# Three norms folded into their predecessors, expert weights moved into a shared tile, and one more unit of lag

**Profiler page.** One profiled execution on the slowest core, in us unless ns is written; L12 is line 12 of the kernel. 1 busy time (PEld: TensorE's weight loads), 2 busy tenths in 40 slices (PEclk: granted clock), 3 DMA queues, 4 the chain that ended last, 5 costly groups with the idle time before them and its releaser, 6 DMA issues. The chain is left out here.

```text
span 770.9 us, 15968 instructions
## 1 busy us (share of the span) xinstructions
PE 664.5 (86%) x6133; PEld 383.0 (50%) x6133; DVE 472.6 (61%) x1153; ACT 351.3 (46%) x842; POOL 128.3 (17%) x241
## 2 busy tenths in 40 slices
PE   4679998889998768999998686779787999999996
PEld 1345665467675634343443352477335555555552
DVE  3978954346565324366466433675457889989993
ACT  4557875224655533222221323400373676666662
POOL 0223342001221201100000000082011222122210
PEclk9868999899999988999999857789998999999997
DMA  7920000000000020698100000000200001101100
GB/s 229 304 110 1 2 2 1 1 1 1 1 1 0 1 82 1 226 250 190 49 1 0 1 1 1 1 1 13 97 7 22 25 23 30 30 22 39 30 17 14
DMA packets 9356, 35.27 MB, mean 46 GB/s; under 512 B 2617, under 2 KB 3769, under 8 KB 8513
## 3 DMA queue, kind: packets, MB, share of 16 engines
q1 hardware_dynamic: 8098, 30.03, 13.2%
q0 software_dynamic: 1184, 4.23, 1.8%
HBM read 29.76 MB, written 0.56 MB: 39 GB/s over the span
## 5 line engine op out<-in xcount | busy, mean ns | idle before, releaser
L1843 POOL COPY vblk<-e5d_v 32x128 f32<-32x128 f32 x128 | 37.3, 292 | 180.9 <-ACT e5d_v L2096 128.1
L1213 ACT ACTIVATE f2b_sil<-f2b_g_ps 128x512 f32<-128x512 f32 x44 | 26.3, 597 | 87.0 <-PE f2b_u_ps L1191 87.0
L1258 DVE TENSOR_TENSOR f2b_hid<-f2b_sil,f2b_u_ps 128x512 f32<-128x512 f32 x44 | 30.2, 687 | 50.3 <-ACT f2b_sil L1213 50.3
L1205 PE MATMUL f2b_y_ps<-f2b_hid,f_w 128*128 128x512 f32 x88 | 45.1, 606 | 5.9 <-DVE f2b_hid L1266 5.4
L2131 ACT ACTIVATE e5d_p<-e5d_p 128x512 f32<-128x512 f32 x64 | 40.2, 628 | 19.9 <-DVE e5d_p L2151 19.8
L2147 DVE TENSOR_REDUCE e5d_nmax<-e5d_s_ps 128x16 f32<-128x512 f32 x64 | 44.3, 692 | 6.8 <-PE e5d_s_ps L2024 4.5
L1190 PE MATMUL f2b_g_ps<-f_xr,f_w 128*128 128x512 f32 x88 | 47.1, 617 | 1.1 <-DVE f2b_hid L1258 1.1
L1191 PE MATMUL f2b_u_ps<-f_xr,f_w 128*128 128x512 f32 x88 | 46.6, 612 | 0.0
L2151 DVE TENSOR_TENSOR e5d_p<-e5d_s_ps,e5d_nmax 128x512 f32<-128x512 f32 x64 | 44.2, 691 | 2.2
L2024 PE MATMUL e5d_s_ps<-kblk,e5d_qt 64*32 64x256 f32 x1024 | 42.9, 392 | 1.2 <-DVE e5d_t_p L1090 1.2
L2069 PE MATMUL e5d_t_o_ps<-const,e5d_p 128*128 128x128 f32 x256 | 42.4, 288 | 0.0
(11 more groups left out here) (419 smaller groups left out, 1431.5 us busy)
## 6 DMA issues: line engine op xcount, KB each, us to landing
wd<-in_wd SPq DMA_DIRECT2D x1, 5120.0 KB, 35.2
f_w<-in_ffn SPq DMA_DIRECT2D x11, 384.0 KB, 5.4
f2b_gate_bc<-gates POOLq DMA_DIRECT2D x8, 512.0 KB, 5.4
kblk<-e5d_kt SPq DMA_DIRECT2D x120, 32.0 KB, 1.9
ytm<-in_y_tm SPq DMA_DIRECT2D x1, 3492.0 KB, 40.6
yT<-in_y_t SPq DMA_DIRECT2D x1, 3084.0 KB
ytm<-in_y_tm SPq DMA_DIRECT2D x1, 2619.0 KB, 23.8
w<-in_qkvo SPq DMA_DIRECT2D x1, 2060.0 KB, 7.5
```

Source lines behind the costliest of these rows:

```text
L1205: nc.tensor.matmul(y_ps[:, h, :], w[:, c // 2, at:at + 128], hid[:, m % RING, :], start=(c == 0), stop=(c == CHUNKS - 1)).then_inc(y_ready, 1)
L1843: return engine(to, v_sb[b * NQ:(b + 1) * NQ, u % 2, :, j * NQ:(j + 1) * NQ] .rearrange("p t (g d) -> p t g d", g=4))
```

**Timings so far.**

- time, median of 3 (range): 773.43 us (772.88 to 774.97)
- profiled execution: its time, its span: 772.59 us, 770.9 us
- TensorE busy: 664.5 us (86%)
- VectorE busy: 472.6 us (61%)
- ScalarE busy: 351.3 us (46%)
- GpSimd busy: 128.3 us (17%)
- granted TensorE clock, mean: 0.923 of full
- stretch 270 to 290 us (around n2 and f2n): TensorE busy 12.46 of 20 us, clock 0.84
- stretch 320 to 385 us (feed-forward loop): TensorE busy 63.84 of 65 us, clock 0.99
- stretch 461 to 481 us (around n4 and r4n): TensorE busy 12.56 of 20 us, clock 0.75

**Task.**

```python
x = x + _L0_xattn_ref(ctx_768, _layernorm(x), ...)   # inside: latents = layernorm(latents, g, b)
x = x + _L0_attn_ref(_layernorm(x), ...)             # differential attention
x = x + _L0_ffn_ref(_layernorm(x), ...)              # inside: rmsnorm(x, ffn_w), top-2 of 8 experts
x = x + _L1_xattn_ref(_layernorm(x), ctx_768, ...)   # context attention
x = x + _L1_attn_ref(_layernorm(x), ...)             # inside: rmsnorm(x, norm1), then delta rule
x = x + _L1_ffn_ref(_layernorm(x), ...)              # experts with attention
```

**Patch.** The latent norm n0l is folded into n0: its variance is scaled by 1 + 1e-5, and gain and shift are applied directly. n2 and n4 each get a second Ln/Exp pass on the same variance, whose result goes through VectorE into a shared tile `h`; f2n and r4n are gone. The multiply by the gain is one instruction with the multiply by the inverse. The expert weights of the feed-forward stage lie in the tile of the differential weights, and five of the eleven loads are issued at the start of the main differential block. The down product comes 10 units behind instead of 9.

```diff
@@ norm_stage
+            if twice is not None:
+                for h in range(NH2):
+                    act.wait_ge(var_ready, h + 1)
+                    nc.scalar.activation(half(inv2, h), var[0:feats, h, :], ACT.Ln, scale=twice[2],
+                                         bias=S.eps(twice[3])[0:feats, :]).then_inc(log2_ready, 1)
+                    act.wait_ge(log2_ready, h + 1)
+                    nc.scalar.activation(half(inv2, h), half(inv2, h), ACT.Exp, scale=-0.5).then_inc(inv2_ready, 1)
             for h in range(NH2):
                 act.wait_ge(var_ready, h + 1)
-                nc.scalar.activation(half(inv, h), var[0:feats, h, :], ACT.Ln,
+                nc.scalar.activation(half(inv, h), var[0:feats, h, :], ACT.Ln, scale=scale,
...
+            if twice is not None:
+                for h in range(NH2):
+                    dve.wait_ge(inv2_ready, h + 1)
+                    nc.vector.scalar_tensor_tensor(out=half(twice[0], h), in0=body(h), scalar=twice[1], in1=half(inv2, h),
+                                                   op0=ALU.mult, op1=ALU.mult).then_inc(done2, 1)
...
                 else:
-                    nc.vector.tensor_scalar(half(dst, h), half(dst, h), gain, shift,
-                                            ALU.mult, ALU.add).then_inc(done, 1)
+                    nc.vector.scalar_tensor_tensor(out=half(dst, h), in0=body(h), scalar=gain, in1=half(inv, h),
+                                                   op0=ALU.mult, op1=ALU.mult).then_inc(scaled, 1)
+                    dve.wait_ge(scaled, h + 1)
+                    nc.vector.tensor_scalar(half(dst, h), half(dst, h), shift, None, ALU.add).then_inc(done, 1)
@@ cross_stage
-            ready = norm_stage(nc, S, "n0", S.xT, S.xn, 1e-5, centre=C("c128"), mean=C("j128"), within=(inner, block))
-            norm_stage(nc, S, "n0l", S.xn, S.xn, 1e-5, centre=C("c128"), mean=C("j128"), gain=C("l_g"), shift=C("l_b"),
-                       before=first_moments, within=(inner, block), ready=ready)
+            norm_stage(nc, S, "n0", S.xT, S.xn, 1e-10, centre=C("c128"), mean=C("j128"), gain=C("l_g"), shift=C("l_b"),
+                       within=(inner, block), scale=1.0 + 1e-5)
+
+            @block.vector
+            def _(dve):
+                first_moments(dve)
@@ diff_stage
+            @block.sync
+            def _(sp):
+                for n in range(FFN_FIRST):
+                    sp.dma_start(S.ffn_w[:, n, :], dram["ffn"][n, :, :]).then_inc(S.ffn_in[n], 16)
...
             norm_stage(nc, S, "n2", S.xT, S.xn, 1e-5, centre=C("c128"), mean=C("j128"),
-                       within=(inner, block), ready=added)
+                       within=(inner, block), ready=added, twice=(S.h, C("ffn_w"), 1.0 + 1e-6, 1e-11))
@@ ffn_stage
-        FIRST = 4
-        xr = sb("xr", [128, TOK])
+        FIRST = FFN_FIRST
+        xr = S.h
...
-            @block.sync
-            def _(sp):
-                for n in range(FIRST):
-                    sp.dma_start(w[:, n, :], dram["ffn"][n, :, :]).then_inc(w_in[n], 16)
-
-            norm_stage(nc, S, "f2n", S.xn, xr, 1e-6, mean=C("j128"), gain=C("ffn_w"), within=(inner, block))
...
-            GATE_LAG, DOWN_LAG, RING, HELD = 8, 9, 14, 4
+            GATE_LAG, DOWN_LAG, RING, HELD = 8, 10, 14, 4
@@ context_stage
             norm_stage(nc, S, "n4", S.xT, S.xn, 1e-5, centre=C("c128"), mean=C("j128"),
-                       within=(inner, block), ready=added)
+                       within=(inner, block), ready=added, twice=(S.h, C("norm1"), 1.0 + 1e-6, 1e-11))
@@ delta_stage
-        x1, h1 = sb("x1", [128, TOK]), sb("h1", [128, TOK])
+        x1, h1 = sb("x1", [128, TOK]), S.h
-        norm_stage(nc, S, "r4n", S.xn, h1, 1e-6, mean=C("j128"), gain=C("norm1"))
@@ program
+        S.wd = csb("wd", [128, 5 * 2048])
+        S.ffn_w = S.wd[:, 0:FFN_PAIRS * FFN_WIDTH].rearrange("p (n c) -> p n c", n=FFN_PAIRS)
```

More of the change, by code:

```diff
@@ L26 @@
 FIRST_CONST = 256
+FFN_PAIRS, FFN_FIRST, FFN_WIDTH = 11, 5, 2 * 384
 HC, DHC = 2, 64
@@ L106, in norm_stage @@
 def norm_stage(nc, S, name, src, dst, eps, feats=D, centre=None, mean=None, gain=None, shift=None,
-               relu=False, tables=False, before=None, within=None, ready=None, banks=None):
+               tables=False, before=None, within=None, ready=None, banks=None, scale=1.0, twice=None):
     with ExitStack() as own:
@@ L122, in norm_stage @@
         inv = sb("inv", [feats, TOK])
+        inv2 = None if twice is None else sb("inv2", [feats, TOK])
         centred = None
@@ L131, in norm_stage @@
         log_ready, inv_ready, scaled, done = sem("log"), sem("invd"), sem("scaled"), sem("done")
-        relued = sem("relued") if relu else None
+        log2_ready, inv2_ready, done2 = sem("log2"), sem("invd2"), sem("done2")
         def half(t, h):
@@ L183, in _ @@
                                             ALU.mult).then_inc(done, 1)
[L184 to L189, removed]
-                                            ALU.mult, ALU.add).then_inc(done, 1)
-                    dve.wait_ge(done, h + 1)
-                    nc.vector.tensor_scalar(half(dst, h), half(square, h), 0.0, None, ALU.max).then_inc(relued, 1)
                 elif shift is None:
-                    nc.vector.tensor_scalar(half(dst, h), half(dst, h), gain, None,
-                                            ALU.mult).then_inc(done, 1)
-                else:
-                    nc.vector.tensor_scalar(half(dst, h), half(dst, h), gain, shift,
-                                            ALU.mult, ALU.add).then_inc(done, 1)
-    return relued if relu else done
+                    nc.vector.scalar_tensor_tensor(out=half(dst, h), in0=body(h), scalar=gain, in1=half(inv, h),
+                                                   op0=ALU.mult, op1=ALU.mult).then_inc(done, 1)
+                else:
+                    nc.vector.scalar_tensor_tensor(out=half(dst, h), in0=body(h), scalar=gain, in1=half(inv, h),
+                                                   op0=ALU.mult, op1=ALU.mult).then_inc(scaled, 1)
+                    dve.wait_ge(scaled, h + 1)
+                    nc.vector.tensor_scalar(half(dst, h), half(dst, h), shift, None, ALU.add).then_inc(done, 1)
+    return done if twice is None else (done2, done)
 def cross_stage(nc, S, dram):
@@ L1122, in ffn_stage @@
         PAIRS = CHUNKS // 2
-        FIRST = 4
-        xr = sb("xr", [128, TOK])
+        FIRST = FFN_FIRST
+        xr = S.h
         gates = sb("gates", [128, NT, EXPERTS])
[L1126 to L1129, removed]
-            @block.sync
-            def _(sp):
-                for n in range(FIRST):
-                    sp.dma_start(w[:, n, :], dram["ffn"][n, :, :]).then_inc(w_in[n], 16)
-            norm_stage(nc, S, "f2n", S.xn, xr, 1e-6, mean=C("j128"), gain=C("ffn_w"), within=(inner, block))
+        w, w_in = S.ffn_w, S.ffn_in
         with ExitStack() as inner:
@@ L2182, in _ @@
                     spread(nc.vector.tensor_copy, dve.wait_ge, v_spread_dve, n, slice(0, 2))
-EPS = (1e-5, 1e-6)
+EPS = (1e-5, 1e-6, 1e-10, 1e-11)
 def program(nc, dram):
@@ L2194, in program @@
         S.sem = lambda n: ctx.enter_context(nc.semaphore(n))
-        S.xT, S.xn = sb("xT", [D, TOK]), sb("xn", [D, TOK])
+        S.xT, S.xn, S.h = sb("xT", [D, TOK]), sb("xn", [D, TOK]), sb("h", [D, TOK])
         S.const, S.vec, S.wts = sb("const", [128, N_CONST]), sb("vec", [128, N_VEC]), sb("wts", [128, N_WTS])
@@ L2208, in program @@
         S.mask = csb("mask", [128, B // 2 * MASK_WORDS], I32)
-        diff_weights = ExitStack()
-        S.wd = diff_weights.enter_context(nc.sbuf_tensor("wd", [128, 5 * 2048], F32))
+        S.wd = csb("wd", [128, 5 * 2048])
+        S.ffn_w = S.wd[:, 0:FFN_PAIRS * FFN_WIDTH].rearrange("p (n c) -> p n c", n=FFN_PAIRS)
+        S.ffn_in = [S.sem(f"ffn_in{n}") for n in range(FFN_PAIRS)]
         eps_set = S.sem("eps_set")
@@ L2243, in program @@
         recycle()
-        diff_weights.close()
         S.yT = csb("yT", [DC + 1, B * SC])
```

**Outcome.** Change in run time: -3.2%.

The changed kernel takes 747.79 us (745.17 to 758.82, 4 runs) against 773.15 us before: a ratio of 0.968, 95% interval 0.9585 to 0.9774. That is faster, and by more than the range of the prediction held. The ratio leaves out the run of 758.82 us, whose mean granted clock was 0.915 against 0.934 to 0.938 in the other three. The profiled executions have spans of 770.9 and 743.3 us, 27.6 us apart.

A forecast was written before the change was run, and what follows sets the result against it. Junctions were taken as bound by serial norm steps and stage barriers, the feed-forward loop by TensorE (98%). Gains 4.8 + 4.6 + 1.6 + 5.5 + 1 = 17.5 us, kept at about 17, gave 756.5 us, range 752.5 to 761.0.

The forecast's parts named there:

- feed-forward junction: From n2 to the router product: the f2n norm between goes, a second Ln/Exp pass of 2.5 us comes; gain 4.8 us.
- delta junction: From n4 to the delta projections: a barrier of about 1.2 us and a 2.5 us second pass stay; gain 4.6 us.
- At the start: In n0l, four multiply and gain steps go, two shift adds of about half a us come; gain about 1.6 us.
- one unit more of lag: Feed-forward loop: gives TensorE 1.7 us of products in the first wait, covers the rest before down products; gain 5.5 us.
- about 1 us of lower clock behind the first wait: Feed-forward loop: four products at about 0.85 instead of 0.43 us; without the pause perhaps 1 us returns.
- The early fetch: Feed-forward weights: loading them earlier removes no wait, since they had landed before; no gain counted.
- The sum of 17.5 us, held at 17: Whole kernel: all five gains added, kept at about 17 us since waits hidden now may show.
- the clock only as a danger: Slower case: second passes cost 5 us, stages still wait elsewhere, longer TensorE pauses lower the clock; about 776 us, chance 0.01.

**Why the prediction was right in most of its terms and wrong in its total.**

**The main cause of the gain is the work and waits taken off the path, 18 us; what went past the forecast is the granted clock, above all of the context attention, where it made another 8 us.** With idle products that keep the clock up there in both kernels, the kernel before took 764.36 us and the changed one 745.53 us, 18.8 us apart; the same products alone, with none of the change, took the kernel before from 773.1 to 764.4 us, its context attention from 28.4 to 20.5 us.

- *At the feed-forward junction, from n2 to the router product, a whole norm and a barrier go, a second Ln/Exp pass of 2.5 us comes, gain 4.8 us.* Right: from the first Ln of the norm to the router product 12.10 us became 7.34, and the second pass delays the next multiply by 2.48 us.
- *At the delta junction, from n4 to the projections of the delta rule, the same, 4.6 us.* Right: from the first Ln of n4 to the projections 11.64 us became 6.92.
- *At the start four multiply and gain steps go and two shift adds come in ahead of the statistics, about 1.6 us.* About right. The second stage starts 1.9 us earlier in the profiled pair, and 1.2 us by the medians of five profiles each. The forecast's own figures give 2.45 - 2 x 0.5 = 1.45 us; the statistics started only 0.44 us later (15.06 instead of 14.62), not a whole us: the first add runs from 13.42 to 13.91 us, where VectorE would wait for ScalarE's second Exp, which ends at 13.84.
- *In the feed-forward loop one unit more of lag covers the waits ahead of the down products, 5.5 us, and about 1 us of lower clock behind the first wait comes back.* Right in the sum, off in both parts, and that they cancelled is luck. The loop is 6.6 us shorter. The wait ahead of the down products fell from 5.9 to 1.7 us, 4.2 and not 5.5, since 1.7 us stay in the drain; TensorE's busy time in the loop fell by 2.4 us and not 1 (124.06 to 121.63). The lower clock behind the first wait isn't tied to that wait: with idle products added only behind the loop the kernel before had the wait (1.76 us) without it, and a loop of 129.2 us. With the lag alone put back the loop was 5.2 us longer, with the lag alone put into the kernel before it was 7.3 us shorter, so it was the lag and not the early loads or the shared weight tile.
- *The early fetch removes no wait.* Nothing contradicts it: with the old place of the weights and only the lag changed, the loop is as short (123.8 us) as in the changed kernel (124.5 us).
- *The sum of 17.5 us, held at 17, is the whole effect.* This step failed. The terms came to 18.0 us, but the sum put the change of all other stages at nothing. The profile before showed the context attention at a granted clock of 0.57: the stage takes 28.4 us where the clock falls in its first turns and 20.5 us where it doesn't, with the same instructions. The changed kernel's profiled run had the short one, 8.0 us less; with smaller shifts of the clock in three other places 9.6 us came on top of the terms. The forecast named the clock only as a danger (longer pauses lower it), and gave its rise 1 us in the loop.

Does the change cause the better clock? That stays open. No part of it is enough to hold the clock: with 0.86 us of idle products added just ahead of the last down product the changed kernel had the long attention (29.3 us) and took 757.6 us. Nor is the kernel before bound to the low clock: 8 of its 39 runs took 762.5 to 766.1 us instead of some 773, and shifted by 1.93 us of idle products it had the short attention (20.5 us) in its profiled run. But most runs of that shifted kernel were slower than the profiled one, so a shift is no reliable lever. Holding TensorE back ahead of the projections, by 1.2 us in the changed kernel and 2.7 us in the kernel before, was meant to swap the two lengths and didn't (20.5 and 29.1 us). Three of the four runs of the changed kernel took 745.2 to 750.2 us, by their size those with the short attention, against 8 of 39 before; whether the change makes it likelier, and what decides when the clock falls, was not shown. The median of 747.79 us so holds a share of clock that another small edit can take away.

The Trainium skill, on the page "TensorE: Matmul & The Clock Gate", in Part 1 (the HAM clock gate), gives these two levels of 1.2 and 2.4 GHz, and says that the number of matmuls at the lower level differs from run to run of one kernel with the phase of the gate at the kernel's start. The traces agree on the levels and on the difference between runs: the stretches away from a change of the clock read 0.50 or 1.00, and the kernel before has runs near 764 and near 773 us. That the phase at the start makes this difference no run here shows. The same part puts the penalty of getting up to speed under 1% of a typical kernel's span and advises against fitting it to a count of slow matmuls; here the lower clock in one stage alone costs 8.0 of 773 us, 1.0%, beside 18 us that the change takes off the path.

**What to carry to other kernels.**

Where two norms follow each other, the second can be had from the first one's variance; what it costs is one pass of Ln and Exp per half (1.24 us here), and what it saves is the chain and its stage barrier, which lay on the path here though no engine was busy all through them. A stage of thin products (here 97x32 and 86x32 operands) should be costed at both levels of the clock before a sum is called complete: a stretch in the profile at 0.5 may come back, or go, between two edits, and even between two runs of one kernel. To judge such an edit, make the clock equal in both kernels first, for instance by idle products in the pauses at the start of the stage.

**What the runs showed of the hardware.**

- The context attention kept whichever clock it had after its first turns, in all eight profiled kernels without idle products in it; with them it read 0.98 and 0.96. At half the clock (0.51) TensorE was busy 20.77 of 24.90 us and the clock didn't rise; at full clock it was busy only 12.30 of 16.93 us and the clock didn't fall.
- More work made the kernel faster: three idle products in the attention and three ahead of it saved 8.8 us in the median (773.12 to 764.36 us).
- With a 512-column idle product of 0.86 us put among back-to-back products the changed kernel took about 10 us more in the median (747.8 to 757.6 us), and its profiled attention 8.8 us more (20.45 to 29.27 us). One of the four runs without the product took 758.82 us, too, so that the product is the cause is likely, not shown.
